# Weights' transfers, plain products and the last sum of a ConvNet/MLP block on eight cores

### Which function is being tuned?

```python
w_sym = (weight + rot90(weight, 1) + rot90(weight, 2) + rot90(weight, 3)) * 0.25
x = x + dwconv7x7(ln_c(x), w_sym)            # ln over the 192 channels
t = to_tokens(x)                             # (16, 1024, 192)
def bitlinear(x, W, b):                      # groups: 5 of 3 images, 5 of out-features
    Wb = sign(W - mean(W, by group))         # rows beyond 5 groups stay zero
    y = einsum('btc,oc->bto', x, Wb) + b
    return clip(y * 128 / (max(abs(y), by group of images) + 1e-5), -128 + 1e-5, 128 - 1e-5)
h = gelu(bitlinear(ln_t(t), W1, b1))         # 192 -> 768, exact gelu
t = t + bitlinear(h, W2, b2)                 # 768 -> 192
```

### What was edited?

- The four transfers of the weights are issued behind the bands of the second unit instead of ahead of all bands, and the ten sums over the weights are spread as 1, 4 and 5 over the first three units instead of 2, 4 and 4.
- The plain products are fewer: 6 instead of 24 between the first turns of the lower and the upper channels, 24 and 12 instead of 32 and 16 during the first normalization, none instead of 8 before the first convolution.
- The lower channels of X are no longer turned back in pieces during the kernel and copied by ScalarE. They are turned after the last chunk of the second layer into all eight banks of PSUM, 16 columns ahead of the second `spread` and 16 behind it, and the final sum reads them there. The upper channels are turned back after the last unit's sum and copied as before.

```diff
 COPIED = (3, 5, 7, 9, 11)
-SUMS_OF = {0: (0, 2), 1: (2, 6), 2: (6, 10)}
+SUMS_OF = {0: (0, 1), 1: (1, 5), 2: (5, 10)}
 SUMS = 3
...
-BUSY_START, BUSY_WAIT, BUSY_TURN = 44, 24, 3
-BUSY_CONV, BUSY_NORMAL, BUSY_COLUMNS, BUSY_TOKENS, BUSY_HIDDEN, BUSY_SECOND = 32, 16, 8, 22, 6, 4
+BUSY_START, BUSY_WAIT, BUSY_TURN = 44, 6, 3
+BUSY_CONV, BUSY_NORMAL, BUSY_COLUMNS, BUSY_TOKENS, BUSY_HIDDEN, BUSY_SECOND = 24, 12, 0, 22, 6, 4
...
         m2b = [bank[i][:, 0:HT] for i in (6, 7)]
-        home = [bank[i][:, 0:BACKW * R] for i in (0, 5, 7, 1, 2, 0, 5, 4, 5, 0, 1, 2)]
+        home_up = [bank[i][:, 0:BACKW * R] for i in (0, 5, 1, 2)]
         across = bank[3][:, 0:P]
...
-        BACKS = W // BACKW + WH // BACKW
-        BACK_FIRST = W // BACKW
-        BACK_USED = (None,) * 5 + (0, 1) + (None,) * 5
-        BACK_ROWS, BACK_LATE = 7, 9
+        BACKS = W // BACKW
+        BACKS_UP = WH // BACKW
+        BACK_ORDER = (0, 1, 2, 4, 6, 5, 7, 3)
+        BACK_AHEAD = 4
...
             sp.wait_ge(ld_x[1], 16 * B)
-            for rp in (slice(0, RP1 // 16 * 16), slice(RP1 // 16 * 16, RP1)):
-                sp.dma_start(w1w[rp], f1[rp]).then_inc(ld_w, 16)
-            for rp in (slice(0, RP2 // 16 * 16), slice(RP2 // 16 * 16, RP2)):
-                sp.dma_start(w2w[rp], f2[rp]).then_inc(ld_w, 16)
             sp.wait_ge(st_ker, 32)
...
                     sp.dma_start(BAND[k % SLOTS][i * W:(i + 1) * W, c, 0:RUN], band_source(k, c)).then_inc(landed[k % SLOTS], 16)
+                if k == 1:
+                    for rp in (slice(0, RP1 // 16 * 16), slice(RP1 // 16 * 16, RP1)):
+                        sp.dma_start(w1w[rp], f1[rp]).then_inc(ld_w, 16)
+                    for rp in (slice(0, RP2 // 16 * 16), slice(RP2 // 16 * 16, RP2)):
+                        sp.dma_start(w2w[rp], f2[rp]).then_inc(ld_w, 16)
             for b in range(B):
...
             for b in range(B):
-                pool.wait_ge(xev, BACKS)
+                pool.wait_ge(xev, BACKS_UP)
                 pool.wait_ge(scaled, b + 1)
...
-                act.wait_ge(xps, i + 1)
-                if i < BACK_FIRST:
-                    o = OUTL[:, :, :, i * BACKW:(i + 1) * BACKW].rearrange("p b h w -> p w b h")
-                else:
-                    o = X1U[:, (i - BACK_FIRST) * BACKW:(i - BACK_FIRST + 1) * BACKW, :].rearrange("p w (b h) -> p w b h", b=B)
-                src = home[i].rearrange("p (w b h) -> p w b h", w=BACKW, b=B)[:, :, :, 0:H]
+                act.wait_ge(xpu, i + 1)
+                o = X1U[:, i * BACKW:(i + 1) * BACKW, :].rearrange("p w (b h) -> p w b h", b=B)
+                src = home_up[i].rearrange("p (w b h) -> p w b h", w=BACKW, b=B)[:, :, :, 0:H]
                 act.activation(o, src, ACT.Copy).then_inc(xev, 1)
-            for i in range(BACK_ROWS):
+            for i in range(BACKS_UP):
                 bring_back(i)
...
             act.activation(tab[:, 0:1], eps[:, 0:1], ACT.Gelu).then_inc(warm, 1)
-            for i in range(BACK_ROWS, BACK_LATE):
-                bring_back(i)
...
                     gelus(u)
-                if u == 1:
-                    for i in range(BACK_LATE, BACKS):
-                        bring_back(i)
                 if u >= 2:
...
-            dve.wait_ge(xev, BACKS)
+            dve.wait_ge(xev, BACKS_UP)
+            dve.wait_ge(xps, BACKS)
+            rows = psum[:, :].rearrange("p (w n) -> p w n", n=P)
             for b in range(B):
...
                     o = OUTL[:, b, a:z].rearrange("p h w -> p w h")
-                    v.scalar_tensor_tensor(out=o, in0=Y2L[:, :, b * H + a:b * H + z], scalar=gm[:, 9:10], in1=o, op0=ALU.mult,
+                    v.scalar_tensor_tensor(out=o, in0=Y2L[:, :, b * H + a:b * H + z], scalar=gm[:, 9:10],
+                                           in1=rows[:, :, b * HP + a:b * HP + z], op0=ALU.mult,
                                            op1=ALU.add).then_inc(finL, 1)
...
-                if i == 0:
-                    pe.wait_ge(xlo, 2 * NU)
-                if BACK_USED[i] is not None:
-                    pe.wait_ge(xev, BACK_USED[i] + 1)
                 for n in range(BACKW):
-                    at = home[i][:, n * R:(n + 1) * R]
-                    if i < BACK_FIRST:
-                        last = t.transpose(at, X[:, i * BACKW + n, 0:P], identf[0:R, 0:R])
-                    else:
-                        w = (i - BACK_FIRST) * BACKW + n
-                        t.transpose(at, X[:, WH + w, C1:C], identf[0:R, 0:R])
-                        last = t.transpose(at[0:C1], X[:, w, P:C], identf[0:R, 0:R])
+                    at = bank[i][:, n * P:n * P + R]
+                    last = t.transpose(at, X[:, i * BACKW + n, 0:P], identf[0:R, 0:R])
                 last.then_inc(xps, 1)
+
+            def x_back_up(i):
+
+                for n in range(BACKW):
+                    at = home_up[i][:, n * R:(n + 1) * R]
+                    w = i * BACKW + n
+                    t.transpose(at, X[:, WH + w, C1:C], identf[0:R, 0:R])
+                    last = t.transpose(at[0:C1], X[:, w, P:C], identf[0:R, 0:R])
+                last.then_inc(xpu, 1)
...
                     turn_w2(1)
-                    x_back(0)
-                    x_back(1)
...
             pe.wait_ge(prep_done, PREP)
-            x_back(2)
-            pe.wait_ge(x1, NU - 1)
-            for i in range(3, BACK_ROWS):
-                x_back(i)
+            pe.wait_ge(x1, NU)
+            for i in range(BACKS_UP):
+                x_back_up(i)
...
             pe.wait_ge(bias_step, 2)
-            pe.wait_ge(xev, BACK_ROWS)
+            pe.wait_ge(xev, BACKS_UP)
             for s in range(PAIRS):
...
             pe.wait_ge(tlo, 2 * NCH)
-            x_back(BACK_ROWS)
-            x_back(BACK_ROWS + 1)
             spread(0, gmx)
-            for i in range(BACK_LATE, BACKS):
-                x_back(i)
             keep_busy(7, W1A, NT, BUSY_SECOND)
-            pe.wait_ge(xev, BACK_LATE)
...
                 second(u)
+            pe.wait_ge(ev2a, NCH - 1)
+            for i in BACK_ORDER[:BACK_AHEAD]:
+                x_back(i)
             spread(1, gmx2)
+            pe.wait_ge(ev2a, NCH)
+            pe.wait_ge(ev2b, NCH)
+            for i in BACK_ORDER[BACK_AHEAD:]:
+                if i == 3:
+                    pe.wait_ge(gone, 2)
+                x_back(i)
```

More of the change, by code:

```diff
@@ L198, in build @@
         ev2a = sem("ev2a"); ev2b = sem("ev2b"); amx2 = sem("amx2"); gmx2 = sem("gmx2")
-        gsc2_t = sem("gsc2_t"); gsc2 = sem("gsc2"); xps = sem("xps"); xev = sem("xev")
+        gsc2_t = sem("gsc2_t"); gsc2 = sem("gsc2"); xps = sem("xps"); xpu = sem("xpu"); xev = sem("xev")
         scaled = sem("scaled"); finL = sem("finL"); finV = sem("finV"); finP = sem("finP"); st_out = sem("st_out")
```

### What did one profiled run look like?

The page is one execution under the profiler, slowest core; times in us unless marked ns, Lnnn a source line. Parts: engine busy times, 40 slices in busy tenths (PEclk is TensorE's granted clock), DMA queues, the critical chain, the costliest instruction groups (busy, mean ns, idle before and its releaser), DMA issues.

```text
span 187.3 us, 3953 instructions; the slowest of 8 cores (181.1 to 187.3 us)
## 1 busy us (share of the span) xinstructions
PE 147.6 (79%) x1588; PEld 116.8 (62%) x1588; DVE 141.0 (75%) x312; ACT 117.9 (63%) x199; POOL 62.0 (33%) x82
## 2 busy tenths in 40 slices
PE   0367995599989898999959999997999999991000
PEld 0367974499979898899556676744746666660000
DVE  6560497746549575799899899899599999627992
ACT  3000568847982777995676898989999988224000
POOL 8790049605251715421136990000000000001940
PEclk9997899979999999999999999999999999999555
DMA  4992999997999999400000000000000000000446
GB/s 114 223 156 60 153 176 219 221 216 174 221 224 217 223 219 217 95 3 3 3 0 0 3 0 0 3 0 0 2 0 3 0 0 3 2 0 0 152 158 193
DMA packets 5612, 17.14 MB, mean 92 GB/s; under 512 B 2301, under 2 KB 2621, under 8 KB 5594
## 3 DMA queue, kind: packets, MB, share of 16 engines
q1 hardware_dynamic: 4038, 16.66, 40.3%
q10 hardware_dynamic: 1556, 0.23, 0.9%
HBM read 14.34 MB, written 2.55 MB: 90 GB/s over the span
## 4 chain that ended last, share of the span: by engine, by line
PE 53%; DVE 21%; ACT 12%; DMA 7%; issue 2%; DVEq 2%; POOL 1%; SPq 0%; POOLq 0%
PE psum L1049 12%; PE psum L1089 11%; PE psum L946 10%; DMA area<-x 7%; PE psum L1093 6%; ACT area L440 4%; PE psum L896 3%; PE psum L900 3%; DVE xn_words L885 3%; PE psum L904 3%; DVE ST L692 3%; DVE XT L882 2%; PE psum L933 2%; ACT xn_words L420 2%; DVE am L775 2%
## 5 line engine op out<-in xcount | busy, mean ns | idle before, releaser
L946 PE MATMUL psum<-area,XT 128*105 128x128 f16 x504 | 31.4, 219 | 1.5 <-issue 1.5
L946 PEld LDWEIGHTS psum<-area,XT 128*105 128x105 f16 x504 | 29.9, 127 | 2.0 <-issue 1.9
L380 POOL TENSOR_TENSOR xn_words<-area,XT 64x512 f32<-64x512 f32 x3 | 7.4, 2481 | 60.3 <-ACT area L568 60.3
L507 ACT ACTIVATE area<-psum,b1s 128x768 f32<-128x768 f32 x24 | 21.6, 902 | 5.0 <-PE psum L1049 4.1
L662 DVE TENSOR_TENSOR XT<-psum,XT 64x384 f16<-64x384 f32 x24 | 13.4, 560 | 15.0 <-ACT XT L434 14.6
L896 PE MATMUL psum<-ident 128*128 128x128 f16 x148 | 14.0, 263 | 11.1 <-POOL ones L315 7.7
L775 DVE TENSOR_REDUCE am<-area 128x1 f32<-128x1536 f32 (+2 forms) x14 | 20.9, 1512 | 1.0 <-ACT area L507 1.0
L545 ACT ACTIVATE area<-area,gm 128x768 f32<-128x768 f32 x24 | 20.6, 933 | 0.4 <-DVE gm L822 0.4
L403 ACT ACTIVATE X<-psum 105x384 f32<-105x384 f32 x16 | 6.9, 508 | 20.1 <-PE psum L904 20.1
L896 PEld LDWEIGHTS psum<-ident 128*128 128x128 f16 x148 | 11.9, 122 | 12.0 <-POOL ident L300 7.7
L434 ACT ACTIVATE XT<-psum 64x384 f16<-64x384 f32 x24 | 11.8, 492 | 11.8 <-PE psum L933 11.4
(11 more groups left out here) (154 smaller groups left out, 330.6 us busy)
## 6 DMA issues: line engine op xcount, KB each, us to landing
area<-kz_d SPq DMA_DIRECT2D x34, 244.6 KB, 7.3
late<-kz_d SPq DMA_DIRECT2D x9, 244.6 KB, 7.9
area<-x SPq DMA_DIRECT2D x3, 512.0 KB, 7.8
out<-XT SPq DMA_DIRECT2D x2, 512.0 KB, 2.6
area<-x SPq DMA_DIRECT2D x3, 256.0 KB, 11.3
out<-xn_words SPq DMA_DIRECT2D x3, 256.0 KB, 2.9
area<-w SPq DMA_DIRECT2D x1, 540.0 KB
area<-w SPq DMA_DIRECT2D x1, 480.0 KB
```

The costliest lines, as they stand in the source:

```text
L507: act.activation(Y2[s][:, m], m1p[c % 2], ACT.Identity, bias=b1s[:, m:m + 1], scale=1.0).then_inc(ev1, 1)
L946: last = t.matmul(o, XT[:, k * UG + g, pair, a:a + R], BAND[k % SLOTS][:, :, q * KCH + a * KTAP:q * KCH + a * KTAP + 2 * W], start=(a == 0 ...
```

### How fast was the old version?

| | |
|---|---|
| time, median of 3 runs | 188.25 us (187.48 to 189.11) |
| the profiled execution: its own time | 189.15 us |
| its span on the slowest core (core 1) | 187.3 us (the cores: 181.1 to 187.3) |
| TensorE busy | 147.6 us, 79% |
| VectorE busy | 141.0 us, 75% |
| ScalarE busy | 117.9 us, 63% |
| GpSimd busy | 62.0 us, 33% |
| DMA | 17.14 MB, mean 92 GB/s |
| chain that ended last, by engine | TensorE 53%, VectorE 21%, ScalarE 12%, DMA 7% |

### Did it help?

The edit cost 1.8% of the run time.

The changed kernel took 191.69 us (median of 6 runs, 190.29 to 193.5) against 187.32 us before (median of 6, 186.85 to 189.11). The ratio is 1.0178, 95% interval 1.0113 to 1.0243: slower, by about 3.3 us (0.0178 x 187.32).

A forecast was written before the change was run, and what follows sets the result against it. Bound by a chain that changes engines (TensorE, ScalarE, VectorE). Terms 1.6 + 0.3 + 1.2 - 0.5 = 2.6 us saved, from 188.25 to 185.6 us, range 183.4 to 188.3 us.

The forecast's parts named there:

- 18 fewer plain products save 1.6 us, and the weights' move changes nothing: Front: x has landed by then, so 18 fewer products save 1.6 us; moving the weights' transfers leaves the bytes unchanged.
- the eight products taken out ahead of it: Front, before the first convolution: removing them saves at most 0.3 us, since the split operand arrives only then.
- a doubt: Front: ScalarE's weight sums take back part of the gain; called the likeliest miss inside the range, no size given.
- The weights land after ScalarE asks for them: Front, part of the strongest way to slower: late weights stall the next split; with the low clock, two to four microseconds back.
- a clock granted low for longer into the first convolutions: Front, same risk: fewer plain products keep TensorE's clock low; with late weights, two to four microseconds back, giving 190 us.
- The upper channels' turns cost 0.5 us ahead of the tokens: Middle, after the last sum: transposes 2.7 us and products 3.7 us end at 96.0 instead of 95.5 us, losing 0.5 us.
- An operand in PSUM saves 2.1 us in the final adds, the turns around them cost 0.9: End: three adds at 1.4 us instead of 2.1 to 2.2 save 2.1 us; transposes lose 0.9 us; net 1.2 us saved.

### Why was the prediction wrong?

The prediction was 185.6 us, 2.6 us faster. The measured change is 3.3 us slower.

**The main cause is the front's half of the change**: the weights' transfers issued later, one sum over the weights done later, and fewer plain products. Alone it made the kernel 1.0186 times as slow (1.0108 to 1.0263), the whole measured loss; the other half, the turns back, alone cost 0.5%. The convolution, from its first product to the last sum into X, went from 49.4 to 51.3 us on the mean of the cores, and to 53.3 us on two cores of eight. Nine sums over the weights instead of eight now stand on ScalarE between the fourth unit's operands and the product that needs the last sum, for which TensorE waits 1.7 us instead of 0.9. With fewer plain products ahead of it TensorE's granted clock is half, 1.2 GHz, through the first unit (28 products took 3.20 us on the slowest core, 2.10 before), and on some cores again behind the 1.7 us wait (granted clock 0.72 from 54 to 60 us). The 53.3 us are the cores that have both, the second unit at half clock too and the clock lost behind the wait. With the transfers and the sums moved and all plain products kept the time was 1.0176 of before (1.0038 to 1.0315), with fewer products alone 1.0051 (0.9999 to 1.0103). On the mean of the eight cores that is 1.3 us and 0.1 us, and 2.0 us for both together. So most of the loss comes with the weights' part. How much of it is the sum and how much the transfers' place stays open.

**"18 fewer plain products save 1.6 us, and the weights' move changes nothing": this step failed.** The 24 products did stand in the way on every core: TensorE went from them to the upper channels' turns without a wait. But they were priced on the slowest core, where the granted clock was at half until 19.8 us. In the chains of that core and of core 0 before:

```profile
18.26 2.13 PE psum L896 x24
```

```profile
13.54 1.34 PE psum L896 x24
```

At 1.34 us for 24, 18 fewer are 1.0 us and not 1.6. With six left, x had not landed in time everywhere: on five of the eight cores TensorE now waited 0.1 to 0.8 us for it. And the first convolution product, which with the eight products taken out ahead of it was to come 1.9 us earlier, came 0.9 us earlier on the mean core, 35.66 to 34.73. Over all eight kernels it is 35.83 us for the three with all plain products and 35.18 for the five with fewer, 0.65 us apart. Nothing of it was left at the last sum, as the first unit then ran at half clock. The weights' sums were in the chain as ScalarE's longest piece, 4% of the span; that they were re-dealt 1, 4, 5 was passed over in the sum and named only as a doubt, and the move of the transfers was judged by its bytes alone. That part has the larger share of the loss.

**"The weights land after ScalarE asks for them" was named as the risk and hardly happened.** In the traces of before, of the change and of the front's half alone no core's ScalarE waits for a transfer between 36 and 60 us. In the changed kernel with 24 plain products around the first maximum, whose front is the same, two cores' do, for 0.2 and 0.8 us. What stalled TensorE on most cores was the order of the sums. The other half of the same sentence, a clock granted low for longer into the first convolutions, did happen, and its 190 us is nearest to the measured time.

**"The upper channels' turns cost 0.5 us ahead of the tokens": right in kind, too small.** On the one core whose clock stayed full the tokens came 6.6 us behind the last sum where they came 6.0 before, near the 0.5 us forecast. On all cores TensorE had waited 2.6 us for the last sum; on the other seven the clock was at half behind that wait, the 32 transposes took 4.6 us where 2.7 had been reckoned, and the tokens came 8.3 us behind. To the first product of layer 1 it is 1.26 us more on the mean core. The forecast took its rate, 98 ns, from a place where TensorE had been busy.

**What the turns did where they stood was left out of the sum.** Around the first maximum TensorE had 12 and then 24 transposes to do while VectorE found the maximum. Without them it waits 2.6 us for it, and the first chunk of the second layer starts at half clock, on all eight cores. In the kernel before and in the changed one, the chunk's first four products:

```profile
134.12 1.45 PE L1089 MATMUL psum<-area,W2F 128*128 128x384 f32 x4
```

```profile
135.49 2.92 PE L1077 MATMUL psum<-area,W2F 128*128 128x384 f32 x4 [1.33 <-ACT area L541]
```

With 12 plain products ahead of the first spread and 12 behind it the clock was full and the stretch from the first gelu to the second maximum was 1.6 us shorter. This step, at nothing in the sum, is the largest miss outside the front. With the upper channels turned at the first maximum again, the whole changed kernel measured 0.9997 of before (0.9955 to 1.0039) instead of 1.0178. The Trainium skill, "TensorE: Matmul & The Clock Gate", "What's actually happening", puts it as "the default state is throttled, and activity releases the throttle"; this pair of rows agrees, with a granted clock of 0.62 from 133 to 142 us in the changed kernel and 1.00 with the 24 plain products.

**"An operand in PSUM saves 2.1 us in the final adds, the turns around them cost 0.9": the sum nearly right, the reason wrong.** From the first final add to the end it is 2.4 us less, and the turns cost 0.35 us ahead of the adds and 0.33 ahead of the spread (38.09 against 37.76 with a full clock). But an add of 1024 elements with an operand in PSUM takes 1.94 us, not 1.4, and three from SBUF did not all take 2.1 to 2.2: the middle one took 2.88. Before:

```profile
172.60 7.37 POOL L380 TENSOR_TENSOR xn_words<-area,XT 64x512 f32<-64x512 f32 x3 [60.30 <-ACT area L568]
...
175.96 2.88 DVE L882 SCALAR_TENSOR_TENSOR XT<-area,gm,XT 128x1024 f32<-128x1024 f32 x1
...
178.88 1.97 DVE L885 TENSOR_TENSOR xn_words<-area,XT 64x512 f32<-64x512 f32 x1
180.88 2.09 DVE L882 SCALAR_TENSOR_TENSOR XT<-area,gm,XT 128x1024 f32<-128x1024 f32 x1
183.00 1.01 DVE L885 TENSOR_TENSOR xn_words<-area,XT 64x512 f32<-64x512 f32 x1
```

and after:

```profile
176.43 4.41 POOL L381 TENSOR_TENSOR xn_words<-area,XT 64x512 f32<-64x512 f32 x3 [62.53 <-ACT area L561]
178.00 1.81 DVE L881 TENSOR_TENSOR xn_words<-area,XT 64x512 f32<-64x512 f32 x1
179.84 1.94 DVE L877 SCALAR_TENSOR_TENSOR XT<-area,gm,psum 128x1024 f32<-128x1024 f32 x1
181.82 1.01 DVE L881 TENSOR_TENSOR xn_words<-area,XT 64x512 f32<-64x512 f32 x1
182.86 1.94 DVE L877 SCALAR_TENSOR_TENSOR XT<-area,gm,psum 128x1024 f32<-128x1024 f32 x1
```

With both operands in SBUF the large add took 2.88 us while GpSimd's adds ran and 2.09 when they were over. With one operand in PSUM it took 1.94 us in both places. So PSUM itself gives 0.15 us an add, and the rest comes from the large adds and GpSimd's no longer holding each other up. GpSimd's three adds went from 7.4 to 4.4 us, and since they end sooner, VectorE's second small add, which didn't change at all, went from 1.97 to 1.01 us. The first small add, both operands still in SBUF, takes 1.81 us beside GpSimd. That was read from the traces and not tested by itself. The Trainium skill, "SBUF — State Buffer", "Who interferes with whom", states that a VectorE instruction with two SBUF inputs contends with a GpSimd instruction that reads SBUF, and that one with at most one SBUF input, outside the 2-port modes, does not; these traces agree, with 2.88 against 2.09 us for two SBUF inputs and 1.94 both times for one.

### What carries over to other kernels?

- Work that an engine does in a wait is free only there. Moving one of ten sums from a gap of ScalarE to a place where TensorE waits for ScalarE made that wait 0.8 us longer; taking transposes out of TensorE's wait for a maximum cost 1.6 us in the stretch behind it.
- Before a term is priced from the chain of the slowest core, look at the same piece on the others: here 24 products took 2.13 us on it and 1.34 on others.
- Where the slowest core's time is the measure and the cores scatter, read the mean span of all cores beside it. Here it told two parts of a change apart, 1.3 us and 0.1 us, where the times alone left that uncertain.
- Price TensorE's work at the clock of the place where it will stand. The same transpose was 0.09 us apart where TensorE had been busy and, on seven cores of eight, 0.17 us behind a wait of 2.6 us.

### What did the runs show of the hardware?

- Behind a wait of 1.7 us that ends between 50 and 55 us the granted clock fell below full on three cores of eight and stayed full on four others with the same wait, in one and the same execution of the kernel with the front's half of the change alone. The three that lost it were those that had also run the second unit's first products at half clock. But with the transfers and sums moved and all plain products kept, both cores with a wait of 1.7 us lost it too (the next 28 products took 2.26 and 2.83 us instead of 1.75), after two units at full clock. What decides between the cores stays open.
- The f32 add with one operand in PSUM and its output 32 words apart took 1.94 us for 1024 elements (1.9 ns each), while one of 512 elements with an operand in PSUM and an output in runs of 16 without gaps took 0.69 us (1.35 ns each). Whether the output's step is the reason was not tried.
